# Moving norms and inter-chunk mixes to GpSimd, masks and values to ScalarE, and reordering branches, query stacking and expert weights in a decoder layer

## The diff under test

- The last part of each layer norm (the Newton steps of the inverse root, now three of them instead of four, and the scaling) goes from VectorE to GpSimd, except for the last batch's second and third norm; the mix of the inter-chunk means and the first masked keys go there too.
- ScalarE now masks the queries of the later batches and copies out the cross values of the first two batches; VectorE adds the shifts of the later batches one batch at a time.
- The first stack of queries is issued per part, six transfers by SyncE and three by ScalarE, and the shift rows are sent before the judgement.
- The exact-maximum branch is rolled into loops, and the branches sit within the job lists; some jobs are placed elsewhere, and the experts of each batch start at later steps.
- The expert weights are issued in one go, ahead of the seventh group of keys, with a semaphore for each three experts.

The core of the diff:

```diff
-FRONT = [("bound1", 0), ("bound1", 1), ("v1b",), ("gap1",), ("keys", 0)]
+FRONT = [("bound1", 0), ("bound1", 1), ("v1b",), ("keys", 0), ("gap1",)]
 SELF_JOBS = {
     0: [("values", 0), ("means", 0), ("means", 1), ("bv",), ("inter",), ("keys", 1)],
-    1: [("values", 1), ("keys", 2)],
+    1: [("inter_exp",), ("values", 1), ("keys", 2)],
     2: [("values", 2), ("keys", 3), ("turn_o", 1, 0)],
     3: [("turn_n", 1, 0), ("values", 3), ("keys", 4), ("out", 1, 0)],
     4: [("keys", 5), ("turn_o", 1, 1)],
     5: [("turn_n", 1, 1), ("keys", 6), ("out", 1, 1)],
-    6: [("keys", 7), ("turn_o", 1, 2), ("turn_x", 0)],
-    7: [("queries", 0), ("turn_n", 1, 2), ("bound", 0), ("out", 1, 2)],
-    8: [("gap", 0)],
+    6: [("keys", 7), ("turn_o", 1, 2), ("values", 4), ("turn_x", 0), ("values", 5), ("queries", 0)],
+    7: [("turn_n", 1, 2), ("bound", 0), ("out", 1, 2), ("values", 6), ("gap", 0)],
+    8: [("values", 7), ("exact2", 0), ("turn_o", 1, 3)],
 }
+MOE_START = (STEPS + 20, 2 * STEPS + 24, 3 * STEPS + 30, 4 * STEPS + 32)
...
-    add(0, "turn_o", 1, B - 1)
-    add(4, "turn_n", 1, B - 1)
-    add(8, "out", 1, B - 1)
-    for n in range(4):
-        add(1 + 2 * n, "values", 4 + n)
+    add(0, "turn_n", 1, B - 1)
+    add(4, "out", 1, B - 1)
     add(12, "turn_x", 1)
     add(16, "queries", 1)
     for n in range(8):
-        add(8 + 4 * n, "keys", 8 + n)
-        add(10 + 4 * n, "values", 8 + n)
-    add(42, "bound", 1)
-    add(46, "gap", 1)
+        add(4 + 4 * n, "keys", 8 + n)
+        add(6 + 4 * n, "values", 8 + n)
+    add(38, "bound", 1)
+    add(41, "gap", 1)
+    add(45, "exact2", 1)
     for b in range(B):
         at = STEPS * (b + 1)
+        late = b == B - 1
         add(at + 1, "turn_o", 2, b)
-        add(at + 4, "turn_n", 2, b)
+        add(at + 5, "turn_n", 2, b)
         add(at + 8, "out", 2, b)
-        add(at + 12, "turn_y", b)
-        add(at + 16, "gate", b)
-        add(at + 20, "gate_exp", b)
-        m = at + 16
+        add(at + (22 if late else 14), "turn_y", b)
+        add(at + (25 if late else 18), "gate", b)
+        add(at + (29 if late else 22), "gate_exp", b)
+        m = MOE_START[b]
...
+        def newton_step(engine, done, counted, w, ts):
+            v, y, t, nh = (a[:, ts] for a in (var, rstd, root, neg_half))
+            engine.wait_ge(counted, w)
+            w = done(engine.tensor_tensor(t, y, y, ALU.mult))
+            engine.wait_ge(counted, w)
+            w = done(engine.tensor_tensor(t, t, nh, ALU.mult))
+            engine.wait_ge(counted, w)
+            if counted is dve:
+                return done(engine.scalar_tensor_tensor(y, t, 1.5, y, ALU.add, ALU.mult))
+            w = done(engine.tensor_scalar(t, t, 1.5, None, ALU.add))
+            engine.wait_ge(counted, w)
+            return done(engine.tensor_tensor(y, t, y, ALU.mult))
...
+            def stack_first_queries():
+                for j in range(PARTS):
+                    sp.wait_ge(q_split, j + 1)
+                    for i in range(PARTS - 1):
+                        r = EXTRA + (PARTS * i + j) * DH
+                        sp.dma_start(qst[r:r + DH, 0, :, :], qparts[:, 0, j, 0:S]).then_inc(q_stacked[0], 16)
...
-            stack_queries(0)
+            stack_first_queries()
+            stack_shifts(0)
             exact_keys(0)
-            stack_shifts(0)
             load_group(1)
+            load_group(2)
+            load_ctx(3)
...
+            for i, e in enumerate(EXPERTS):
+                sp.dma_start(moe_w[:, e, :], w_moe[e]).then_inc(moe_loaded[i // 3], 16)
             for q in range(6, U):
-                if q < 9:
-                    for e in EXPERTS[3 * (q - 6):3 * (q - 6) + 3]:
-                        sp.dma_start(moe_w[:, e, :], w_moe[e]).then_inc(ld["moe"], 16)
...
-                        pe.wait_ge(exp_done, STEPS)
-                    for i in range(2):
-                        pe.wait_ge(max2_loaded[c], 16 * (i + 1))
-                        with pe.Fori(0, H) as h:
-                            for a in range(CHUNKS):
-                                pe.wait_ge(max2_q_ready[c], 2 * h + 2 * H * i + a + 1)
-                                pe.wait_ge(max2_taken[c], 2 * h + 2 * H * i + a + 1)
-                                for k in range(4):
-                                    for m in range(PARTS * PARTS):
-                                        last = pe.matmul(ps[:, k, 0:401], max_q[:, m // PARTS, :], max_k[:, m % PARTS, 400 * k:400 * k + 401], start=(m == 0), stop=(m == PARTS * PARTS - 1))
-                                last.then_inc(max2_scored[c], 1)
+                        pe.wait_ge(exp_done, issued[0])
+                    with pe.Fori(0, 4 * H) as h:
+                        with pe.Fori(0, 4) as k:
+                            pe.wait_ge(max2_q_ready[c], h + 1)
+                            pe.wait_ge(max2_taken[c], h + 1)
+                            for m in range(PARTS * PARTS):
+                                last = pe.matmul(ps[:, bass.ds(k, 1), 0:401], max_q[:, m // PARTS, :], max_k[:, m % PARTS, bass.ds(400 * k, 401)], start=(m == 0), stop=(m == PARTS * PARTS - 1))
+                            last.then_inc(max2_scored[c], 1)
...
-                    pe.wait_ge(ld["moe"], 16 * (E + 1))
+                if b == 0 and i % 3 == 0 and piece == 0:
+                    pe.wait_ge(moe_loaded[i // 3], 16 * 3)
...
-            exact_maxima2(0)
...
-                if m == STEPS:
-                    exact_maxima2(1)
...
+            def mask_rest():
+                sc.wait_ge(nat_q, 2)
+                sc.wait_ge(ld["cst"], 16)
+                sc.activation(qm[:, 0, S:N], qf[:, S:N], ACT.Copy, scale=even)
+                sc.activation(qm[:, 1, S:N], qf[:, S:N], ACT.Copy, scale=odd).then_inc(q_rest_masked, 1)
+
+            def values_out(n):
+                if n >= 8:
+                    return
+                b, c = divmod(n, 4)
+                src, free = out_of(("values", n))
+                t, v = 4 * c, VG[c]
+                rows = LK[t]
+                sc.activation(vst[0:rows, b, t:t + v, :, 0:DH], ps[0:rows, src, 0:v * D].rearrange("p (t h d) -> p t h d", t=v, h=H), ACT.Copy).then_inc(free, 1)
...
+                    sc.wait_ge(q_split, 3)
+                    for j in range(PARTS):
+                        r = EXTRA + (PARTS * 2 + j) * DH
+                        sc.dma_start(qst[r:r + DH, 0, :, :], qparts[:, 0, j, 0:S]).then_inc(q_stacked[0], 16)
...
-            def mask_keys(b):
...
-            def other_queries():
-                ve.wait_ge(nat_q, 2)
-                w = done(ve.tensor_scalar(qm[:, 0, S:N], qf[:, S:N], even, None, ALU.mult))
-                w = done(ve.tensor_scalar(qm[:, 1, S:N], qf[:, S:N], odd, None, ALU.mult))
-                ve.wait_ge(dve, w)
-                add_shifts(slice(S, N)).then_inc(shift1_ready, 1)
+            def other_queries(b):
+                ve.wait_ge(q_rest_masked, 1)
+                add_shifts(slice(b * S, (b + 1) * S)).then_inc(shift1_ready, 1)
...
-                for b in range(B):
...
-                last.then_inc(inter_ready, 1)
...
-                for _ in range(4):
...
-                inverse_root(ts)
+                y = rstd[:, ts].bitcast(I32)
+                done(ve.tensor_scalar(neg_half[:, ts], var[:, ts], -0.5, None, ALU.mult))
+                w = done(ve.tensor_scalar(y, var[:, ts].bitcast(I32), 1, None, ALU.logical_shift_right))
+                ve.wait_ge(dve, w)
+                seed = ve.tensor_scalar(y, y, -1, 0x5F3759DF, ALU.mult, ALU.add)
+                if not here:
+                    seed.then_inc(ln_seeded[kind], 1)
+                    return
+                w = done(seed)
+                for _ in range(3):
+                    w = newton_step(ve, done, dve, w, ts)
+                ve.wait_ge(dve, w)
                 for t in range(first, first + count):
                     last = ve.tensor_scalar(xs[:, t, :], xs[:, t, :], mv[:, t, 0:1], rstd[:, t:t + 1], ALU.subtract, ALU.mult)
-                last.then_inc(normed, 1)
+                last.then_inc(last_normed[kind - 1], 1)
...
+            def inter_mix():
+                po.wait_ge(inter_ratio, 1)
+                until_copied(po, ("means", 0), ("means", 1))
+                for b in range(B):
+                    m0, m1 = (inter[:, 2 * b + j, :].rearrange("p (h d) -> p h d", h=H) for j in range(2))
+                    done(po.tensor_tensor(mean0[:, :, :], m0, si[:, b, 0, :].unsqueeze(2).broadcast_to([128, H, DH]), ALU.mult))
+                    w = done(po.tensor_tensor(m1, m1, si[:, b, 1, :].unsqueeze(2).broadcast_to([128, H, DH]), ALU.mult))
+                    po.wait_ge(pool_step, w)
+                    po.tensor_tensor(m1, m1, mean0[:, :, :], ALU.add).then_inc(inter_ready, 1)
+                    po.wait_ge(inter_ready, b + 1)
+
+            def norm(first, count, kind, n):
+                ts = slice(first, first + count)
+                po.wait_ge(ln_seeded[kind], n + 1)
```

(134 more changed lines are left out.)

80 lines of the change are left out of this document (40 added, 40 removed).

## What the kernel has to compute

```python
x = layernorm(x + chunked_attention(x))   # chunks of 128 with a full softmax inside, plus a causal softmax over the chunk means
x = layernorm(x + cross_attention(x, ctx, ctx))
x = layernorm(x + moe(x))                 # 8 experts, top 2 by x @ gate_w; plus one shared expert

def swiglu(x, w1, w2, w3):                # hidden size 256
    h = x @ w1
    return h * sigmoid(h) * (x @ w2) @ w3
```

## The kernel as it stood

| | before |
|---|---|
| time, median of 3 runs | 479.05 us (478.12 to 480.92) |
| the profiled execution: time, span | 480.72 us, 478.9 us |
| TensorE (PE) busy | 398.1 us, 83% |
| ScalarE (ACT) busy | 259.5 us, 54% |
| VectorE (DVE) busy | 218.2 us, 46% |
| GpSimd (POOL) busy | 47.6 us, 10% |
| mean granted TensorE clock | 0.927 |

### One profiled run, no edit

The page is one execution under the profiler, slowest core; times in us unless marked ns, Lnnn a source line. Parts: engine busy times, 40 slices in busy tenths (PEclk is TensorE's granted clock), DMA queues, the critical chain, the costliest instruction groups (busy, mean ns, idle before and its releaser), DMA issues. The chain is left out here.

```text
span 478.9 us, 9892 instructions
## 1 busy us (share of the span) xinstructions
PE 398.1 (83%) x3946; PEld 274.3 (57%) x3946; DVE 218.2 (46%) x665; ACT 259.5 (54%) x313; POOL 47.6 (10%) x53
## 2 busy tenths in 40 slices
PE   5776958089899949809999999999999999996693
PEld 2665846066455425405666766666676666665592
DVE  2879476324675401311422427523235642246876
ACT  3452553047486745804777675877766677730120
POOL 5525326000211100000000000000000000000000
PEclk9798898559999998957999999999999999998998
DMA  8110660346756486470414345233232300000000
GB/s 264 43 51 27 111 140 27 54 70 81 122 133 157 110 177 162 93 121 2 62 32 65 51 81 70 38 51 59 43 57 49 54 1 1 1 0 1 12 0 12
DMA packets 22641, 32.17 MB, mean 67 GB/s; under 512 B 2688, under 2 KB 15936, under 8 KB 22592
## 3 DMA queue, kind: packets, MB, share of 16 engines
q1 hardware_dynamic: 22592, 31.49, 34.4%
HBM read 23.58 MB, written 5.44 MB: 61 GB/s over the span
## 5 line engine op out<-in xcount | busy, mean ns | idle before, releaser
L851 ACT ACTIVATE probs<-ps 128x1024 f32<-128x1024 f32 (+1 forms) x208 | 200.3, 1023 | 121.4 <-PE ps L616 120.7
L616 PE MATMUL ps<-qst,kst 96*128 96x256 bf16 (+1 forms) x832 | 115.2, 279 | 24.4 <-DMA qst<-shp 11.6
L616 PEld LDWEIGHTS ps<-qst,kst 96*128 96x128 bf16 (+1 forms) x832 | 76.0, 100 | 65.8 <-issue 31.1
L629 PE MATMUL ps<-probs,vst 128*9 128x256 f32 (+1 forms) x1664 | 104.3, 387 | 0.5 <-DVE osb L1039 0.5
L657 PE MATMUL ps<-xsT,late 128*128 128x256 f32 x288 | 75.8, 393 | 21.0 <-issue 11.5
L657 PEld LDWEIGHTS ps<-xsT,late 128*128 128x128 f32 x288 | 50.8, 194 | 30.7 <-issue 14.6
L629 PEld LDWEIGHTS ps<-probs,vst 128*9 128x9 f32 (+1 forms) x1664 | 39.8, 91 | 48.7 <-issue 16.3
L1199 DVE SCALAR_TENSOR_TENSOR mid<-mid,ps 128x512 f32<-128x512 f32 x36 | 24.7, 685 | 78.2 <-ACT mid L816 78.2
L668 PE MATMUL ps<-late,mid 128*128 128x128 f32 x288 | 39.9, 279 | 1.2 <-DVE mid L1199 0.7
L668 PEld LDWEIGHTS ps<-late,mid 128*128 128x128 f32 x288 | 37.0, 194 | 4.3 <-issue 1.9
L816 ACT ACTIVATE mid<-ps 128x512 f32<-128x512 f32 x36 | 21.6, 600 | 31.6 <-PE ps L657 31.6
(11 more groups left out here) (150 smaller groups left out, 304.2 us busy)
## 6 DMA issues: line engine op xcount, KB each, us to landing
kst<-key_parts SPq DMA_DIRECT2D x144, 100.1 KB
key_parts<-late SPq DMA_DIRECT2D x12, 300.0 KB, 4.9
late<-in_w_moe SPq DMA_DIRECT2D x9, 384.0 KB, 9.3
late<-in_ctxT SPq DMA_DIRECT2D x4, 800.5 KB, 11.4
qst<-qparts SPq DMA_DIRECT2D x36, 64.0 KB
key_parts<-late SPq DMA_DIRECT2D x4, 300.8 KB, 9.5
xsT<-in_xT SPq DMA_DIRECT2D x1, 512.0 KB, 3.8
xs<-in_x SPq DMA_DIRECT2D x1, 512.0 KB, 8.8
```

The costliest lines, as they stand in the source:

```text
L616: last = pe.matmul(ps[0:LK[k], 2 * (m % 2) + j // 2, (j % 2) * S:(j % 2 + 1) * S], kst[0:ROWS, s, j, 128 * k:128 * k + LK[k]], qst[0:ROWS, ...
L629: last = pe.matmul(ps[32 * j:32 * j + VW, O_BANK, 0:S], vst[0:LK[k], b, k, HG * g + j, :], probs[0:LK[k], m % NP, j * S:(j + 1) * S], star ...
L851: sc.activation(probs[0:LK[k], m % NP, :], ps[0:LK[k], 2 * (m % 2):2 * (m % 2) + 2, :].rearrange("p b n -> p (b n)"), ACT.Exp, scale=SCALE ...
```

## Forecast, written ahead of the run

TensorE was taken to bound the kernel; terms of 8, 5, 4, 11.5, 2 and 3 us summed to 33.5 us, giving about 445.5 us. Some returning as waits for GpSimd made it 449 us, range 438 to 459.

## On the chip

Run time went down by 5.9%.

| | before | after |
|---|---|---|
| time, median | 479.99 us (478.12 to 482.09, 4 runs) | 452.24 us (451.18 to 458.73, 4 runs) |
| ratio of the times, 95% interval | | 0.9413 (0.9353 to 0.9473) |
| the profiled execution: time, span | 480.72 us, 478.9 us | 451.39 us, 449.5 us |
| TensorE busy | 398.1 us, 83% | 396.4 us, 88% |
| VectorE, ScalarE, GpSimd busy | 218.2, 259.5, 47.6 us | 184.9, 265.8, 94.9 us |

The ratio leaves out the run of 458.73 us, in which the kernel after was in a slower state.

What follows compares the result with a forecast made beforehand.

Steps and rivals of the forecast that it cites:

- TensorE bounds it and its work stays: Whole kernel: TensorE bounds it where its slices stand at 9, no matmuls are removed; 81 us of idle time can be won.
- The wait at the first expert is the landing of the last weights: First expert: TensorE waits 11.51 us for the last three weights; issued all at 170 us they arrive in time, winning 11.5 us.
- 2 us of slow running: After the waits at the second branch and first expert: matmuls ran slow, and avoiding that gives 2 us.
- The wait of 6.55 us at the second branch is the jump over the unrolled body: Second branch: the unnamed TensorE wait is the jump over the unrolled body; a looped body keeps part, 4 us won.
- VectorE paces the self-attention ticks: Self-attention ticks: VectorE sets the pace; taking work off it, with earlier first scores, wins 8 us.
- The new stack of queries brings the first scores 5 us earlier: Before cross-attention: issuing six stacks by part, three from ScalarE, and the shifts at once brings the scores 5 us earlier.
- The end wins 3 us: Kernel end: the third batch's experts cover the 4.20 us wait behind the last batch's second norm, winning 3 us.

## Looking back

### Why the prediction was right, and where its sum was not

The forecast was 449 us, between 438 and 459; the measured median is 452.24 us against 479.99 us, a ratio of 0.9413 (0.9353 to 0.9473). The main cause is the removal of two long waits of TensorE in a row, between 172 and 216 us. With just these two edits in the kernel before (all nine expert weights issued in one go, and the branch body rolled into loops) the ratio was 0.9563 (0.9523 to 0.9602): about 21 of the 28 us. Point by point (cross-attention runs in 208 steps, 52 for each batch; the second batch begins at step 52), by the places in the two timelines:

- **TensorE bounds it and its work stays.** It held: 398.1 us busy before, 396.4 after, and of the 29.4 us by which the span fell 27.7 were its idle time.
- **The wait at the first expert is the landing of the last weights: 11.5 us, and most of 2 us of slow running.** It held, mechanism and size. With the weights in one go alone the ratio was 0.9733 (0.9637 to 0.9829), about 13 us, and the wait was gone; in the changed kernel the stage around it, steps 52 to 78, took 13.8 us less. In the kernel before the last transfer of weights left at 201.1 us, and the slowest of the last three took 14.5 us to land: TensorE went on at 215.70 us.
- **The wait of 6.55 us at the second branch is the jump over the unrolled body, worth 4 us.** The mechanism held, the size was too small: with the body rolled at its old place, and nothing else, no wait was left (0.77 us, for ScalarE), and TensorE took 7.4 us less from the scores in front of the branch to the first expert. The Trainium skill, "Runtime: NRT & Kernel Launch", section "Instruction fetch mechanics", says that a taken branch whose target is out of the fetched window must wait for a DMA of the target page; the trace agrees: the wait vanished with the skipped length, and two packets of instruction queues (16 KB at 176.9 us, 8 KB at 178.2 us) lie within it, with the DMA engines 97.7% busy with data, where the rolled body has none. That they are TensorE's, and that the busy DMA engines made the wait longer, is likely but not shown. What the forecast left out is that this gain couldn't come alone. Rolled alone, the kernel had a ratio of 0.9976 (0.9930 to 1.0022): in its profiled execution TensorE reached the first expert 8.7 us earlier and waited there the longer (24.65 us), because the last three weights left only at 203.99 us, behind a stack of queries in the same queue. Weights alone gave 2.7%, the branch alone 0.2%, both 4.4%.
- **VectorE paces the self-attention ticks, and unloading it wins 8 us.** This step failed. Up to the fourth tick 10.3 us had been won; at the last tick 1.9 us were left (about 3 us, going by all traces taken), and 2.0 us had been won before the first tick. From the fourth tick to the last TensorE's idle time rose from 5.1 to 10.0 us: it waited 3.65 us for keys masked on GpSimd and 4.57 us for the norm ended there. The rest is work: 16 matmuls of the second batch's value projections, 3.0 us, had been put into these ticks. GpSimd needed 7.2 us from the seed (the first guess of the inverse root, which the Newton steps refine) to the end of the first norm, VectorE 3.6 us before with a Newton step more. Putting all norms back on VectorE made no difference that the times resolve (0.9411 against 0.9413, each within 0.7%): the norm ended 4.5 us earlier, and VectorE's copy of the heads' output stood behind it, so TensorE waited 4.14 us for that copy. In an in-order list the norm holds up one or the other. In cross-attention too TensorE waited for norms on GpSimd, 4.0 us in three waits. What the masks on GpSimd cost was not tried apart.
- **The new stack of queries brings the first scores 5 us earlier.** Between the last tick and the first scores 7.4 us were won, but not all by the stack. With the old stack put back the scores came 4.0 us later in the profiled execution, of which about 2.3 us are the stack's, by a run with the same hold-up of VectorE; the timed ratio of 0.9410 doesn't tell it from the change. What made the rest was not tried apart. The timeline shows one candidate: the projection of the queries now stands in front of the last tick's scores, so that splitting the queries began 1.4 us behind the start of those scores (74.09 us) where it was 5.5 us before (80.16 us).
- **The end wins 3 us, since the third batch's experts cover the last norm.** The wait was mended by about that: from the last scores to the last expert TensorE's idle time fell from 9.7 to 6.9 us. It was not covered whole, as the norm runs on VectorE, which also makes the hidden values of the next expert, so that TensorE waited 3.59 us for them. But the stage failed with the other sign and took 55.1 us instead of 50.6, by a term that the sum left out: the later places put 36 more of the experts' matmuls behind the last scores, and TensorE's busy time there rose from 40.9 to 48.2 us. A part of that is a lower clock: the granted clock was 0.83 from 400 to 420 us, and eight matmuls took 3.78 us instead of 1.89. With the experts at their old places the tail took 47.9 us, but the cross-attention stage 9.0 us more; the work only moved, and which is better is not settled.

By the stage table, 1.9 + 7.4 + 8.1 + 13.8 + 2.2 - 4.0 = 29.4 us of span, the last term being up to the end of the span; 33.5 us was the forecast sum, and 30 us what was taken of it. That these agree so well is in part luck. Up to the first cross scores 9.3 us came of the 13 forecast, and the end gave 7 us less than its 3; the stage with the branch gave 8.1 us instead of 4, and 2.2 us came from cross-attention, where none were forecast.

### What to carry to other kernels

Two waits in a row on different things add up only where the second moves with the first: here a wait for a transfer that was issued late in a queue took back what was won ahead of it, so mend the last wait first, and judge an edit that shows no gain by the trace before it is thrown away. An engine that is off the critical path for a whole norm is still on it if a copy behind the norm in its list is needed sooner; moving the norm to a slower engine traded one wait for the other. A branch whose body is never run can cost by the length of that body: here 6.55 us with 144 unrolled matmuls in it, nothing visible with nine in two loops. When jobs are moved to cover a wait, count the work that is left behind the last step too: the wait here shrank by 2.8 us, and the stage grew by 4.5.

### What the runs showed of the hardware

**A cast on VectorE is held by a memset on GpSimd.** A cast from float32 to bf16 took 0.43 us for 128x512 and 0.40 us for 16x512 by itself. One that began beside GpSimd's memset of 24x6408 (5.43 us, once 5.69) took 2.47 us (before), 5.3 us (128x512, in three of the kernels) or 2.52 us (16x512, after), and ended 0.27 to 0.29 us behind the end of the memset each time (before: memset from 76.92 to 82.35 us, cast to 82.63 us):

```profile
76.92 5.43 POOL L1308 MEMSET kst<- 24x6408 f32 x1 [0.78 <-PE ps L513]
80.16 2.47 DVE L1107 CAST qparts<-qf 128x512 bf16<-128x512 f32 x1 [1.34 <-ACT probs L791]
```

The subtraction between the casts kept its 0.69 us beside the memset. The memset of 5.69 us, of which 0.26 us are more than in the others, is the one that began within a cast. The Trainium skill, "SBUF — State Buffer", section "SBUF: two separate sides", says that VectorE and GpSimd share a port pair under an exclusive lock which the first to start holds for its whole instruction, and that an instruction of VectorE with two inputs in SBUF needs the pair only against one of GpSimd that reads SBUF; the trace agrees in both, as the cast and the memset wait for each other and the subtraction, with two inputs, does not. By when it starts within the memset a cast loses 2.0 to 4.9 us in front of the first cross scores, and this differs from kernel to kernel here without any edit at that place: with the new stack those scores came at 87.69 us after the short hold-up, and at 89.40 and 89.60 us after the long one.

**Skipping a short body left no visible wait.** The same branch cost 6.55 us (5.75 us in another kernel) with the long body, with packets of instruction queues within the wait, and nothing visible with the rolled one, where ScalarE was the only thing that TensorE waited for (0.77 us).

**Issuing isn't a fixed cost.** The nine transfers of one stack of queries took 6.39, 12.73, 16.28 and 21.34 us to issue from SyncE. The longer ones stood behind key groups and expert weights in the queue, and what came next in it left later; what sets the time is not shown.
